# Time mix of an RWKV-like block: two pairs of PSUM banks swapped, the gate's mix half a slot and a product one slot earlier

## The chip, the cores and the metric

The kernel runs on one core of a Trainium2 chip. The metric is the device time of one execution in microseconds; for several executions the median is given.

## The reference, cut to what matters

Sixteen batches of 256 tokens with 512 features pass through four layers: a cross attention, a small cross attention, an RWKV-like block and another cross attention with an MLP. The change lies in the RWKV-like block, in its first half, the time mix:

```python
xa = _ln(x, ln1_w, ln1_b)
sx = jnp.concatenate([state[:, 1:2] - xa[:, :1], xa[:, :-1] - xa[:, 1:]], axis=1)
xxx = jnp.tanh((xa + sx * maa_x) @ maa_w1).reshape(b, l, 5, DM)
xxx = jnp.einsum('blfd,fde->blfe', xxx, maa_w2)
xm = xa[:, :, None] + sx[:, :, None] * (maa_stack + xxx)
xk, xw, xv, xr, xg = (xm[:, :, j] for j in range(5))
w = jnp.exp(-jnp.exp(time_decay + jnp.tanh(xw @ td_w1) @ td_w2)).reshape(b, l, h, s_)
r = (xr @ Wr.T).reshape(b, l, h, s_)
k = (xk @ Wk.T).reshape(b, l, h, s_)
v = (xv @ Wv.T).reshape(b, l, h, s_)
g = jax.nn.silu(xg @ Wg.T)
...
    out = jnp.einsum('bhi,bhij->bhj', r_t, u * a + s)
    s = a + w_t[..., :, None] * s
...
og = ((og - m) / jnp.sqrt(va + 1e-05)).reshape(b, l, e) * gn_w + gn_b
x1 = x + og * g @ Wo.T
```

The recurrence over `l` = 256 tokens is done for two tokens at a time, with 32 heads of 16 x 16 states. `z` in the kernel is `og * g`.

## The kernel before, in words

`time_mix` (line 735) runs one loop on each engine over 18 turns `c`. A turn has 16 slots, one for each unit of the recurrence of a batch; PE, ACT and DVE count 32 half slots `s`, POOL and SP count 16 slots `s`. In turn `c` three batches are worked on: the front part of batch `c` (normalised input, shift, mixes, projections), the recurrence of batch `c - 1`, and the tail of batch `c - 2` (group norm, product with the gate). Each engine has a queue in the order of the code; waits on semaphores tie the queues together, so an instruction that waits holds all that stands behind it on its engine.

The front part of a batch: PE transposes the normalised `xn` (L146), ACT writes `xaT` (L1082), DVE makes the difference `sx` (L1194) and the mixed input `xi` (L1613). PE's down-projection (L936) makes 160 rows in two banks; ACT puts their tanh into `C_tx` (L1091, L1092). Five up-projections `up(b, i, ...)` (L897, two banks each) follow, one for each of v, w, k, r and g in the order `ORDER`; behind each, DVE makes the mix, `(up + maa_stack) * sx`, into a `C_mix` tile (L1187, four instructions), and POOL adds `xaT` (L1328, counted by the signal `added`). Then PE projects: Wv, the decay, Wk, Wr, Wg (L885, L955, L964). The two halves of Wg go through a tanh on ACT (`C_th`, L1130) and are made into the gate `C_gT` by DVE (L1239).

The recurrence, unit by unit: SP loads `v` broadcast into `C_V` (L855), DVE multiplies it by k (L1260, the "product" below), POOL adds pairs of tokens (L1345), DVE scans (L1271), POOL multiplies by r (L1335), and PE's head sum (`reduce`, L997, four matmuls with `C_gather`) adds the unit into the bank `YB`. `YB` has two halves; a group of four units fills one of them. Two groups on, the head sum that starts a new accumulation waits for `yev`, the signal of DVE's eviction of y (`evict_y`, L1279, into `C_yT`). The eviction of the first half of a batch stands in DVE's half slot 20, and the head sum that waits for it in PE's half slot 21, ahead of Wr.

The tail: the mean of y (L1013), centring (L1285), square, variance (L1025), square root and reciprocal, whose spread over the heads PE writes into the banks `FB` (L1041, half slot 18), DVE's product into `C_zT` (L1300, half slot 19, signal `zn`), the scale on ACT (L1158, signal `zev`), and POOL's product with the gate (L1382, signal `z_made`), which SP stores.

Banks: `FA` and `FB` are pairs of PSUM banks that all of the front part and the tail take in turn; in the profile `vbank` is `FA` (and the pair for k), `bank` the others, `FB` among them. The tables `MIX_AT` (DVE half slot: which mix) and `ADD_AT` (POOL slot: which sum) set the places of the mixes and sums; index 4 is the gate's.

Quoted, the wait of the head sum and the order in a half slot of PE:

```python
if q == 0 and G % 2 == 0 and G:
    PE.wait_ge(*yev(G // 2))
...
done = units(c, s // 2, 2)
if done is not None and s % 2:
    reduce(done)
if c >= 2:
    tail(c - 2, s)
...
if c < B:
    front(c, s)
```

## Time and profile before

| | us |
|---|---|
| median of 3 runs | 4426.78 |
| lowest and highest of them | 4422.47, 4427.94 |
| the profiled execution's own time | 4419.5 |
| its span in the trace | 4417.8 |
| PE busy in the span | 3954.5 (90%) |
| DVE busy | 2566.4 (58%) |
| POOL busy | 2517.9 (57%) |
| ACT busy | 1756.8 (40%) |

The span is one execution on the chip, from the first instruction to the last. Busy times are sums over all stages, and each stage has a limit of its own. The loop of the time mix runs from about 1120 to 2460 us of the span. A line of a timeline gives start, duration, engine, line, operation, output and inputs, how many instructions are merged into it, and in brackets how long the engine had been idle before it and which instruction it waited for. Names lose their buffer numbers.

### The profile page before, as it was taken

How to read it: one execution, taken by the hardware profiler on the slowest of the kernel's cores; microseconds unless marked ns; L12 is line 12 of the kernel's file. 1: busy time of each engine (PE TensorE's matmuls, PEld its weight loads, DVE VectorE, ACT ScalarE, POOL GpSimd, SP SyncE). 2: the span in 40 equal slices, each digit the busy share in tenths (PEclk: the TensorE clock that was granted, in tenths of full speed). 3: DMA queues.
4: the chain of work that ended last, by engine and by line, in shares of the span. 5: the costliest groups of instructions: out<-in, count | busy, mean ns of one | idle time of the engine just before them, and what ended most of it. 6: DMA issues, size and time to landing. Idle time of an engine off the chain costs nothing. (4 is left out here: it accounts for less than half of the span.)

```text
span 4417.8 us, 68982 instructions
## 1 busy us (share of the span) xinstructions
PE 3954.5 (90%) x24992; PEld 3199.5 (72%) x24992; DVE 2566.4 (58%) x5804; ACT 1756.8 (40%) x4451; POOL 2517.9 (57%) x2106
## 2 busy tenths in 40 slices
PE   6999996999789998999987699969999987999999
PEld 5777775898566666666664588757777767999998
DVE  5777664343477778777787466556767753121211
ACT  4666664332122222222222333346666653333332
POOL 3776765111388888888888466537777761111110
PEclk9999998999788898888887799979999988999999
DMA  4555443322345444444444222154444423000000
GB/s 130 126 126 125 122 125 91 123 86 68 74 120 138 113 128 133 122 133 120 126 129 124 91 67 68 48 135 121 121 121 121 121 72 103 27 22 20 30 20 20
DMA packets 312930, 431.54 MB, mean 98 GB/s; under 512 B 69808, under 2 KB 217776, under 8 KB 312592
## 3 DMA queue, kind: packets, MB, share of 16 engines
q1 hardware_dynamic: 305680, 401.96, 34.6%
q0 software_dynamic: 6912, 25.17, 1.4%
q8 instruction: 200, 3.28, 0.3%
q14 instruction: 138, 1.13, 0.1%
HBM read 267.64 MB, written 58.72 MB: 74 GB/s over the span
## 5 line engine op out<-in xcount | busy, mean ns | idle before, releaser
L1335 POOL TENSOR_TENSOR C_V<-C_S,C_rT 128x1024 f32<-128x1024 f32 x256 | 552.1, 2157 | 129.3 <-DVE C_S L1271 128.8
L697 POOL TENSOR_SCALAR A_s<-A_s,A_rsum 128x256 f32<-128x256 f32 x512 | 473.7, 942 | 206.2 <-DVE A_rsum L670 204.2
L697 POOL TENSOR_SCALAR E_s<-E_s,E_rsum 128x256 f32<-128x256 f32 x512 | 473.3, 942 | 188.5 <-DVE E_rsum L670 188.5
L2009 DVE TENSOR_TENSOR F_hp_lo<-F_h,F_hp_hi 128x512 fp32r<-128x512 f32 x128 | 89.6, 700 | 465.3 <-ACT F_hp_hi L1974 465.2
L1271 DVE TENSOR_TENSOR_SCAN C_S<-bank,C_K 128x512 f32<-128x512 f32 x256 | 310.6, 1213 | 45.5 <-POOL C_K L1345 35.2
L491 ACT ACTIVATE E_s<-E_s,E_smin 128x256 f32<-128x256 f32 x512 | 256.1, 502 | 194.5 <-DVE E_smin L584 190.1
L491 ACT ACTIVATE A_s<-A_s,A_smin 128x256 f32<-128x256 f32 x512 | 256.0, 502 | 194.4 <-DVE A_smin L584 188.1
L1260 DVE TENSOR_TENSOR C_V<-C_V,vbank 128x1024 f32<-128x1024 f32 x256 | 307.7, 1202 | 13.9 <-DMA C_V<-act_vT 13.9
L1345 POOL TENSOR_TENSOR C_K<-C_V 128x508 f32<-128x508 f32 x256 | 276.0, 1078 | 54.5 <-DVE C_V L1260 54.4
L997 PE MATMUL bank<-C_V,C_gather 128*32 128x256 f32 x2048 | 188.4, 433 | 74.4 <-DVE C_yT L1279 50.6
L584 DVE CUSTOM_DVE_ANT_0 E_s<-vbank,E_mb 128x256 f32<-128x256 f32 x512 | 194.4, 416 | 53.9 <-PE vbank L374 53.7
L584 DVE CUSTOM_DVE_ANT_0 A_s<-vbank,A_mb 128x256 f32<-128x256 f32 x512 | 194.5, 416 | 43.8 <-PE vbank L374 42.4
L2042 POOL TENSOR_TENSOR F_aTp_lo<-F_aT,F_aTp_hi 128x1024 fp32r<-128x1024 f32 x16 | 38.4, 2398 | 314.9 <-ACT F_aTp_hi L1992 314.9
L117 PE MATMUL bank<-w_pj_hi,F_hp_lo 128*128 128x512 f32 x512 | 202.2, 395 | 0.0
L117 PE MATMUL bank<-w_pj_hi,F_hp_hi 128*128 128x512 f32 x512 | 202.2, 395 | 0.0
L117 PE MATMUL bank<-w_pj_lo,F_hp_hi 128*128 128x512 f32 x512 | 201.8, 394 | 0.0
L385 PE MATMUL bank<-ident,E_s 128*128 128x128 f32 x1024 | 162.9, 283 | 38.5 <-POOL E_s L697 26.4
L385 PE MATMUL bank<-ident,A_s 128*128 128x128 f32 x1024 | 160.3, 280 | 35.4 <-POOL A_s L697 26.8
L1328 POOL TENSOR_TENSOR C_mix<-C_mix,C_xaT 128x1024 f32<-128x1024 f32 x80 | 174.4, 2180 | 24.1 <-DVE C_mix L1187 24.1
L385 PEld LDWEIGHTS bank<-ident,E_s 128*128 128x128 f32 x1024 | 116.8, 143 | 87.4 <-POOL E_s L697 49.8
L385 PEld LDWEIGHTS bank<-ident,A_s 128*128 128x128 f32 x1024 | 116.6, 141 | 84.0 <-POOL A_s L697 56.5
L997 PEld LDWEIGHTS bank<-C_V,C_gather 128*32 128x32 f32 x2048 | 46.5, 113 | 159.7 <-issue 121.9
(402 smaller groups left out, 12407.3 us busy)
## 6 DMA issues: line engine op xcount, KB each, us to landing
C_V<-act_vT SPq DMA_DIRECT2D x256, 512.0 KB
A_Qs<-A_QKp_hi SPq DMA_DIRECT2D x128, 128.0 KB, 2.5
A_Ks<-A_QKp_hi SPq DMA_DIRECT2D x128, 128.0 KB, 2.5
E_Ks<-E_QKp_hi SPq DMA_DIRECT2D x128, 128.0 KB, 2.5
E_Qs<-E_QKp_hi SPq DMA_DIRECT2D x128, 128.0 KB, 2.5
A_raw<-in_ctx SPq DMA_DIRECT2D x16, 512.0 KB, 4.1
A_whole<-in_xT SPq DMA_DIRECT2D x16, 512.0 KB, 5.2
A_Qs<-A_QKp_lo SPq DMA_DIRECT2D x64, 128.0 KB, 2.6
```

Source lines behind the costliest of these rows:

```text
L117: ins = PE.matmul(out, lhs[x], rhs[y], start=first and i == 0 and j == 0, stop=last and i == n - 1 and j == 2)
L385: ins = PE.transpose(tb[:, kt * T + t * P:kt * T + (t + 1) * P], sm[h % NS][:, t, kt * P:(kt + 1) * P], ident[:, :])
L491: ins = ACTE.activation(sm[h % NS][:, t, :], sm[h % NS][:, t, :], ACT.Exp, scale=-1.0, bias=smin_t[:, t, h:h + 1], accum_out=ssum[:, t, h: ...
L584: DVE.tensor_tensor_reduce(out=sm[h % NS][:, t, :], in0=sb[h % 2][:, t * T:(t + 1) * T], in1=mb[b % 2][:, :], scale=1.0, scalar=FMAX, op0= ...
L697: POOL.tensor_scalar(sm[h % NS][:, t, :], sm[h % NS][:, t, :], rsum_t[:, t, h:h + 1], None, ALU.mult).then_inc(*normed.inc())
L997: ins = PE.matmul(YB[32 * j:32 * (j + 1), G % 2 * T:(G % 2 + 1) * T], gather[:, q, :], Vk[N % NV][:, j, :], start=q == 0, stop=q == QN - 1)
L1260: DVE.tensor_tensor(Vk[N % NV][:, :, :], Vk[N % NV][:, :, :], kb[g // 2][:, None, g % 2 * T:(g % 2 + 1) * T].broadcast_to([P, JQ, T]), ALU ...
L1271: DVE.tensor_tensor_scan(Sx[N % NX][:, :, :].rearrange("p j t -> p (j t)"), WB[:, :], Kp[N % NX][:, :, :].rearrange("p j t -> p (j t)"), 0 ...
L1328: POOL.tensor_tensor(mf[i % 3][:, :, :], mf[i % 3][:, :, :], xaT[:, :, 1:T + 1], ALU.add).then_inc(*added.inc())
L1335: POOL.tensor_tensor(Vk[N % NV][:, :, :].rearrange("p j (t e) -> p j t e", e=2), Sx[N % NX][:, :, :, None].broadcast_to([P, JQ, TP, 2]), r ...
L1345: POOL.tensor_tensor(Kp[N % NX][:, :, 1:TP], v[:, :, 0:T - 2:2], v[:, :, 1:T - 2:2], ALU.add).then_inc(*paired.inc())
L2009: DVE.tensor_tensor(hp[n % NH][1][:, :, :], hf[n % 2][:, :, :], hp[n % NH][0][:, :, :].bitcast(F32), ALU.subtract).then_inc(*lo_h.inc())
```

## The change

The down-projection goes into the banks `FB` in place of `FA`, the first up-projection into `FA` in place of `FB`, the second into `FB` in place of `FA`, and the waits for free banks follow: the down-projection waits for `xaT` (`xa_made`), the first up-projection for the two products with v of the batch before (`cv`, `pv`), and what waited for one of the first two mixes waits for the other. The gate's up-projection moves from PE's half slot 19 to 18, its mix from DVE's half slot 20 to 19, its sum from POOL's slot 11 to 10, and the product with z from POOL's slot 12 to 11. No instruction is added or taken away. Behind the edit in `front` the lines count one less than before.

```diff
--- before.py
+++ after.py
@@ -913,7 +913,7 @@
                         if c2 == 0:
                             PE.wait_ge(*g_made(2 * b + 1))
                         else:
-                            PE.wait_ge(*(centred(2 * (c - 2) + 1) if c >= 2 else mixed(10 * c + 1)))
+                            PE.wait_ge(*(centred(2 * (c - 2) + 1) if c >= 2 else mixed(10 * c + 3)))
                         for i in range(2):
                             ins = PE.matmul(to[0][:, i * T:(i + 1) * T], byhead[:, :], ruk_t[:, 2 * c2 + i, :], start=True, stop=True)
                         ins.then_inc(*cmm.inc())
@@ -921,7 +921,7 @@
                         if c2 == 0:
                             PE.wait_ge(*g_made(2 * b + 2))
                         else:
-                            PE.wait_ge(*(centred(2 * (c - 2) + 2) if c >= 2 else mixed(10 * c + 2)))
+                            PE.wait_ge(*(centred(2 * (c - 2) + 2) if c >= 2 else mixed(10 * c + 4)))
                         PE.matmul(to[1][:, 0:T], byhead[:, :], rk_t[:, 2 * c2:2 * c2 + 2, :].rearrange("p c t -> p (c t)"),
                                   start=True, stop=True).then_inc(*cpmm.inc())
 
@@ -930,19 +930,18 @@
                         if s == 0:
                             PE.wait_ge(*xi(b + 1))
                             for c, rows_ in ((0, P), (1, DM)):
-                                if b:
-                                    PE.wait_ge(*(pv(2 * b - 1) if c else cv(2 * b - 1)))
+                                PE.wait_ge(*xa_made(2 * b + c + 1))
                                 for q in range(KC):
-                                    ins = PE.matmul(FA[c][0:rows_, 0:T], w1[:, q, c * P:c * P + rows_], xi_t[:, q, :],
+                                    ins = PE.matmul(FB[c][0:rows_, 0:T], w1[:, q, c * P:c * P + rows_], xi_t[:, q, :],
                                                     start=q == 0, stop=q == KC - 1)
                             ins.then_inc(*w1mm.inc())
                         elif s == 2:
                             PE.wait_ge(*tx(b + 1))
-                            up(b, 0, FB, xa_made(2 * b + 1), xa_made(2 * b + 2))
+                            up(b, 0, FA, *([cv(2 * b - 1), pv(2 * b - 1)] if b else [xa_made(1), xa_made(2)]))
                         elif s == 3:
-                            up(b, 1, FA, tx(b + 1), tx(b + 1))
+                            up(b, 1, FB, tx(b + 1), tx(b + 1))
                         elif s == 6:
-                            up(b, 2, FA, mixed(10 * b + 3), mixed(10 * b + 4))
+                            up(b, 2, FA, mixed(10 * b + 1), mixed(10 * b + 2))
                         elif s in (8, 9):
                             c2 = s - 8
                             PE.wait_ge(*added(NMIX * b + 1))
@@ -950,7 +949,7 @@
                             plain_T(FA[c2], wv, mf[0], c2).then_inc(*mmp.inc())
                         elif s == 11:
                             PE.wait_ge(*added(NMIX * b + 2))
-                            PE.wait_ge(*(cv(2 * b) if b else mixed(10 * b + 1)))
+                            PE.wait_ge(*(cv(2 * b) if b else mixed(10 * b + 3)))
                             for q in range(KC):
                                 ins = PE.matmul(FB[0][0:DD, 0:T], td1[:, q, :], mf[1][:, q, :], start=q == 0, stop=q == KC - 1)
                             ins.then_inc(*tdmm.inc())
@@ -958,7 +957,7 @@
                             PE.wait_ge(*tdt(b + 1))
                             for c2 in range(2):
                                 if c2:
-                                    PE.wait_ge(*(pv(2 * b) if b else mixed(10 * b + 2)))
+                                    PE.wait_ge(*(pv(2 * b) if b else mixed(10 * b + 4)))
                                 for c in range(2):
                                     m = 2 * c2 + c
                                     ins = PE.matmul(FB[c2][:, c * T:(c + 1) * T], td2[:, 0, m * P:(m + 1) * P], tdt_t[:, :],
@@ -971,7 +970,7 @@
                             if b:
                                 PE.wait_ge(*kv(UN * (b - 1) + UN // 2))
                             plain_T(kb[0], wk, mf[2], 0).then_inc(*mmp.inc())
-                        elif s == 19:
+                        elif s == 18:
                             up(b, 4, FA, mixed(10 * b + 7), mixed(10 * b + 8))
                         elif s in (21, 22):
                             c2 = s - 21
@@ -1004,7 +1003,7 @@
                             PE.wait_ge(*yev(2 * (b + 1)))
                             for c2 in range(2):
                                 if c < B:
-                                    PE.wait_ge(*mixed(10 * c + 1 + c2))
+                                    PE.wait_ge(*mixed(10 * c + 3 + c2))
                                 elif c == B:
                                     PE.wait_ge(*r_made(2 * (B - 1) + c2 + 1))
                                 else:
@@ -1088,8 +1087,8 @@
                             ACTE.wait_ge(*w1mm(b + 1))
                             if b:
                                 ACTE.wait_ge(*w2mm(10 * b))
-                            ACTE.activation(tx_t[:, 0, :], FA[0][:, 0:T], ACT.Tanh)
-                            ACTE.activation(tx_t[0:DM, 1, :], FA[1][0:DM, 0:T], ACT.Tanh).then_inc(*tx.inc())
+                            ACTE.activation(tx_t[:, 0, :], FB[0][:, 0:T], ACT.Tanh)
+                            ACTE.activation(tx_t[0:DM, 1, :], FB[1][0:DM, 0:T], ACT.Tanh).then_inc(*tx.inc())
                         elif s in (9, 10):
                             c2 = s - 9
                             if b:
@@ -1175,7 +1174,7 @@
 
                 def dve_program():
                     def mix(b, i):
-                        f, bank = ORDER[i], FB if i == 0 else FA
+                        f, bank = ORDER[i], FB if i == 1 else FA
                         if i >= 3:
                             DVE.wait_ge(*(mmp(8 * b + 2) if i == 3 else tdmm(b + 1)))
                         elif b:
@@ -1299,7 +1298,7 @@
                                 DVE.wait_ge(*rbc(2 * b + c2 + 1))
                                 DVE.tensor_tensor(chunk2(zT, c2), chunk2(yT[b % 2], c2), as2(FB[c2]), ALU.mult).then_inc(*zn.inc())
 
-                    MIX_AT = {3: 0, 4: 1, 7: 2, 16: 3, 20: 4}
+                    MIX_AT = {3: 0, 4: 1, 7: 2, 16: 3, 19: 4}
                     for s in (17, 21, 28):
                         prepare(0, s)
                     for c in TURNS:
@@ -1355,7 +1354,7 @@
                         POOL.wait_ge(*pv(2 * b + c2 + 1))
                         POOL.tensor_tensor(second, second, pv_t[:, 2 * c2:2 * c2 + 2, :], ALU.add).then_inc(*cvp.inc())
 
-                    ADD_AT = {2: 0, 3: 1, 4: 2, 9: 3, 11: 4}
+                    ADD_AT = {2: 0, 3: 1, 4: 2, 9: 3, 10: 4}
                     norm_rstd(nst, 0, agg, nrm, rstd)
                     for c in TURNS:
                         for s in range(UN):
@@ -1377,7 +1376,7 @@
                                 POOL.tensor_tensor(wl2[c % 2][:, :, :], wl[:, :, 0:T:2], wl[:, :, 1:T:2], ALU.add).then_inc(*w_pair.inc())
                             if c + 1 < B and s == 9:
                                 norm_rstd(nst, c + 1, agg, nrm, rstd)
-                            if c >= 2 and s == 12:
+                            if c >= 2 and s == 11:
                                 POOL.wait_ge(*zev(c - 1))
                                 POOL.tensor_tensor(zT[:, :, :], zT[:, :, :], gT[c % 2][:, :, :], ALU.mult).then_inc(*z_made.inc())
                             if c < B and s == 13:
```

What stands in a row, in a turn with all three batches (buffer numbers shown). PE from the spread of the reciprocals to the first half of Wg, before:

```order
L1041 MATMUL bank6<-ident,C_sq 128x128 x4
L1041 MATMUL bank7<-ident,C_sq 128x128 x4
L997 MATMUL bank4<-C_V7,C_gather 32x256 x4
L897 MATMUL vbank<-C_tx,w_maa_w2b 128x256 x4
L997 MATMUL bank4<-C_V0,C_gather 32x256 x4
L885 MATMUL bank6<-C_mix0,w_Wr 128x256 x8
L885 MATMUL bank7<-C_mix0,w_Wr 128x256 x8
L997 MATMUL bank4<-C_V1,C_gather 32x256 x4
L885 MATMUL vbank<-C_mix1,w_Wg 128x256 x8
```

and now:

```order
L1040 MATMUL bank6<-ident,C_sq 128x128 x4
L1040 MATMUL bank7<-ident,C_sq 128x128 x4
L897 MATMUL vbank<-C_tx,w_maa_w2b 128x256 x4
L996 MATMUL bank4<-C_V7,C_gather 32x256 x4
L996 MATMUL bank4<-C_V0,C_gather 32x256 x4
L885 MATMUL bank6<-C_mix0,w_Wr 128x256 x8
L885 MATMUL bank7<-C_mix0,w_Wr 128x256 x8
L996 MATMUL bank4<-C_V1,C_gather 32x256 x4
L885 MATMUL vbank<-C_mix1,w_Wg 128x256 x8
```

The gate's up-projection (w_maa_w2b) has moved ahead of the head sum of C_V7; the head sum of C_V0 is the one that waits for the eviction of y, in both.

DVE from the second scan behind the reciprocal to the normalisation of the next batch, before:

```order
L1271 SCALAR_TENSOR_TENSOR C_S2<-bank5,C_K2 128x512
L1300 TENSOR_TENSOR C_zT<-C_yT0,bank6 128x512
L1300 TENSOR_TENSOR C_zT<-C_yT0,bank7 128x512
L1260 TENSOR_TENSOR C_V3<-C_V3,vbank 128x1024
L1279 TENSOR_TENSOR C_yT1<-bank4,C_cvT1 128x512
L1187 SCALAR_TENSOR_TENSOR C_mix1<-vbank,c_L2_xattn_maa_stack,C_sx 128x256 x4
L1271 SCALAR_TENSOR_TENSOR C_S0<-bank5,C_K0 128x512
L251 TENSOR_SCALAR C_xn<-C_x,C_agg,C_rstd 128x512 x2
```

and now:

```order
L1270 SCALAR_TENSOR_TENSOR C_S2<-bank5,C_K2 128x512
L1299 TENSOR_TENSOR C_zT<-C_yT0,bank6 128x512
L1299 TENSOR_TENSOR C_zT<-C_yT0,bank7 128x512
L1186 SCALAR_TENSOR_TENSOR C_mix1<-vbank,c_L2_xattn_maa_stack,C_sx 128x256 x4
L1259 TENSOR_TENSOR C_V3<-C_V3,vbank 128x1024
L1278 TENSOR_TENSOR C_yT1<-bank4,C_cvT1 128x512
L1270 SCALAR_TENSOR_TENSOR C_S0<-bank5,C_K0 128x512
L251 TENSOR_SCALAR C_xn<-C_x,C_agg,C_rstd 128x512 x2
```

The gate's mix (C_mix1) has moved ahead of a product (C_V3) and of the eviction of y (C_yT1).

POOL in the slots 10 to 12, before:

```order
L1335 TENSOR_TENSOR C_V1<-C_S2,C_rT1 128x1024
L1345 TENSOR_TENSOR C_K1<-C_V3 128x4x127
L1335 TENSOR_TENSOR C_V2<-C_S0,C_rT1 128x1024
L1345 TENSOR_TENSOR C_K2<-C_V4 128x4x127
L1328 TENSOR_TENSOR C_mix1<-C_mix1,C_xaT 128x1024
L1335 TENSOR_TENSOR C_V3<-C_S1,C_rT1 128x1024
L1345 TENSOR_TENSOR C_K0<-C_V5 128x4x127
L1382 TENSOR_TENSOR C_zT<-C_zT,C_gT0 128x1024
```

and now:

```order
L1334 TENSOR_TENSOR C_V1<-C_S2,C_rT1 128x1024
L1344 TENSOR_TENSOR C_K1<-C_V3 128x4x127
L1327 TENSOR_TENSOR C_mix1<-C_mix1,C_xaT 128x1024
L1334 TENSOR_TENSOR C_V2<-C_S0,C_rT1 128x1024
L1344 TENSOR_TENSOR C_K2<-C_V4 128x4x127
L1381 TENSOR_TENSOR C_zT<-C_zT,C_gT0 128x1024
L1334 TENSOR_TENSOR C_V3<-C_S1,C_rT1 128x1024
L1344 TENSOR_TENSOR C_K0<-C_V5 128x4x127
```

The gate's sum and the product with z have each moved ahead of one multiplication by r and one pair sum.

## Rows read from the trace of the kernel before

**Rows 1.** Stretches of twelve turns (1299.86 to 2259.16): busy of each engine.

```profile
sum 959.30, PE 881.71 PEld 615.08 DVE 757.43 ACT 244.30 POOL 823.59; mean PE 73.48 PEld 51.26 DVE 63.12 ACT 20.36 POOL 68.63
```

**Rows 2.** Waits, 1299.86 to 2338.29: engine, line, waited for: us, times, longest.

```profile
PE vbank L885 <- POOL C_mix L1328: 16.6, 12, 1.4
```

**Rows 3.** Timeline of PE, half slots 18 to 24 of one turn: start, duration.

```profile
2024.41 2.05 PE L1041 MATMUL bank<-ident,C_sq 128*128 128x128 f32 x16
2026.40 0.64 PE L997 MATMUL bank<-C_V,C_gather 128*32 128x256 f32 x8
2026.96 1.99 PE L897 MATMUL vbank<-C_tx,w_maa_w2b 32*128 32x256 f32 x8
2029.07 0.64 PE L997 MATMUL bank<-C_V,C_gather 128*32 128x256 f32 x8
2029.64 7.17 PE L885 MATMUL bank<-C_mix,w_Wr 128*128 128x256 f32 x32
...
2038.76 3.72 PE L885 MATMUL vbank<-C_mix,w_Wg 128*128 128x256 f32 x16 [1.38 <-POOL C_mix L1328]
```

**Rows 4.** Timeline of DVE, the same turn.

```profile
2025.68 1.51 DVE L1300 TENSOR_TENSOR C_zT<-C_yT,bank 128x512 f32<-128x512 f32 x2 [1.53 <-PE bank L1041]
2027.11 1.22 DVE L1260 TENSOR_TENSOR C_V<-C_V,vbank 128x1024 f32<-128x1024 f32 x1
2028.24 0.69 DVE L1279 TENSOR_TENSOR C_yT<-bank,C_cvT 128x512 f32<-128x512 f32 x1
2028.84 1.65 DVE L1187 SCALAR_TENSOR_TENSOR C_mix<-vbank,c_L_xattn_maa_stack,C_sx 128x256 f32<-128x256 f32 x4
2030.41 1.21 DVE L1271 TENSOR_TENSOR_SCAN C_S<-bank,C_K 128x512 f32<-128x512 f32 x1
...
2047.37 0.69 DVE L1239 SCALAR_TENSOR_TENSOR C_gT<-C_th,vbank 128x512 f32<-128x512 f32 x1 [1.41 <-ACT C_th L1130]
```

**Rows 5.** Timeline of POOL, the same turn.

```profile
2029.31 1.03 POOL L1345 TENSOR_TENSOR C_K<-C_V 128x508 f32<-128x508 f32 x1
...
2036.54 2.17 POOL L1328 TENSOR_TENSOR C_mix<-C_mix,C_xaT 128x1024 f32<-128x1024 f32 x1
```

**Rows 6.** Timeline of PE, half slot 21 of the turns 1, 8 and 15.

```profile
1232.23 1.08 PE L997 MATMUL bank<-C_V,C_gather 128*32 128x256 f32 x8 [7.15 <-DVE C_yT L1279]
1233.24 9.02 PE L885 MATMUL bank<-C_mix,w_Wr 128*128 128x256 f32 x32
...
1789.15 0.64 PE L997 MATMUL bank<-C_V,C_gather 128*32 128x256 f32 x8 [2.88 <-DVE C_yT L1279]
1789.71 8.86 PE L885 MATMUL bank<-C_mix,w_Wr 128*128 128x256 f32 x32
...
2350.41 1.08 PE L997 MATMUL bank<-C_V,C_gather 128*32 128x256 f32 x8 [4.76 <-DVE C_yT L1279]
2351.42 9.70 PE L885 MATMUL bank<-C_mix,w_Wr 128*128 128x256 f32 x32
```

**Rows 7.** Timeline of DVE, the product ahead of the eviction in those three turns.

```profile
1230.26 1.22 DVE L1260 TENSOR_TENSOR C_V<-C_V,vbank 128x1024 f32<-128x1024 f32 x1 [1.83 <-DMA C_V<-act_vT]
...
1787.18 1.22 DVE L1260 TENSOR_TENSOR C_V<-C_V,vbank 128x1024 f32<-128x1024 f32 x1 [0.56 <-DMA C_V<-act_vT]
...
2348.44 1.22 DVE L1260 TENSOR_TENSOR C_V<-C_V,vbank 128x1024 f32<-128x1024 f32 x1 [0.71 <-DMA C_V<-act_vT]
```

**Rows 8.** Timeline of PE, start of the next turn: down-projection, and head sum at half slot 5.

```profile
2056.72 3.59 PE L936 MATMUL vbank<-C_xi,w_maa_w 128*128 128x256 f32 x15 [2.07 <-DVE C_cvT L1222]
...
2068.72 1.08 PE L997 MATMUL bank<-C_V,C_gather 128*32 128x256 f32 x8 [2.99 <-DVE C_yT L1279]
```

**Rows 9.** Stretches: length, busy by engine, granted clock (PEclk), DMA share, GB/s.

```profile
2024.00:2066.00 42.00, 37.72 (x230) 26.72 (x223) 34.38 (x46) 9.22 (x25) 35.13 (x24) 1.00 0.57 159
2066.00:2074.00 8.00, 5.28 (x19) 3.31 (x20) 7.48 (x13) 0.00 (x0) 8.00 (x6) 0.57 0.38 133
...
2090.00:2102.00 12.00, 12.00 (x34) 8.03 (x34) 8.12 (x14) 7.53 (x13) 8.39 (x6) 0.51 0.42 106
```

## The prediction

> **What bounds the kernel now.** The change touches one stage, the time mix, so I read that stage. First the table of stretches: twelve turns of its loop, 959.3 us, are 79.9 us each, and in one of them PE is busy 73.5 us, POOL 68.6 and DVE 63.1 [rows 1]. No engine is full, so a turn is set by a loop of waits, and the next views have to show where it runs. The list of waits names one beside the moved work: PE's projections wait 16.6 us, 12 times, for POOL's sum of a mix [rows 2]. Then PE's timeline in one turn, half slots 18 to 24: reciprocals spread (L1041), head sum, up-projection of the gate, head sum, both halves of Wr, head sum, and then the first half of Wg after a wait of 1.38 us for POOL's C_mix [rows 3]. That wait is the only one in the block. The second Wg, the tanh on ACT and DVE's C_gT follow it; DVE waits 1.41 us for that tanh [rows 4], and the scans, the shift and the next turn's down-projection stand behind C_gT in DVE's order. So what starts Wg later or sooner moves the whole turn. POOL is 11 us short of full per turn [rows 1]: it can be late without setting the end.
>
> **What the change removes.** The gate's up-projection goes ahead of a head sum on PE, its mix ahead of a product and an eviction on DVE, its sum ahead of two instructions on POOL. The sum then ends long before Wg wants it: below, the product that POOL waits for ends at 2030.59, one pair sum (1.03) and the sum (2.17) follow [rows 5], so about 2033.9, against a Wg that starts at 2039.7 or later. The wait goes: -1.38 us in 12 turns, 16.6 us [rows 2, 3].
>
> **What it adds.** In the order before, DVE does zT, product, eviction of y, mix; now zT, mix, product, eviction. The head sum at half slot 21 is the first of a new accumulation in YB, and by its wait on `yev` it may not start before that eviction. Wr, Wg and all else on PE are queued behind it. Before, the eviction ended at 2028.24 + 0.69 = 2028.93 [rows 4] and the head sum began at 2029.07 [rows 3], 0.14 later, just as the up-projection ended: a tie. Now:
> - PE begins the up-projection where L1041 lets go, 2026.40, and ends it 1.99 later, 2028.39 [rows 3].
> - DVE sees a PE result about 0.25 us after its end: the first half of L1041's 2.05 us ends at 2025.43, zT starts at 2025.68 [rows 3, 4]. The second pair of the mix starts at 2028.64 and takes half of 1.65: 2029.46.
> - The product takes 1.13 from start to start [rows 4], to 2030.59; the eviction 0.69, to 2031.28; PE starts 0.14 later, at 2031.42.
>
> That is 2.35 us later than 2029.07. Of it 1.38 us is the wait that goes, so Wg starts 0.97 us later than before, and with it the turn: 12 x 0.97 = 11.6 us. Bounds: if the mix could follow zT without waiting for PE, the delay would be its own 1.57 us (2028.84 to 2030.41, start to start), 0.19 net; with the wait, 0.97. I take the upper, because PE cannot deliver sooner than its 1.99 us allow.
>
> In the three other turns PE already waits for the eviction, 7.15, 2.88 and 4.76 us [rows 6], and no wait on POOL goes away. There the mix costs 1.57 less what DVE waits before the product for its load, 1.83, 0.56 and 0.71 [rows 7]: 0, 1.0 and 0.9, together 1.9 us.
>
> **The clock.** The new wait makes PE idle for about 2.4 us between the gate's up-projection and Wr. In the three turns that already idle there, the Wr block that follows took 9.02, 8.86 and 9.70 us [rows 6] against 7.17 [rows 3]: 1.7 to 2.5 us more. The wait of 2.99 before another head sum stands in a stretch granted 0.57, while the block of [rows 3] ran at 1.00 [rows 8, 9]. On the other side a wait of 2.07 ahead of the down-projection [rows 8] lies in the stretch at 1.00. So per turn the bounds are 0 and 1.69 (the price after 2.88 us, the shortest of the three); 2.4 us is between 2.07 and 2.88, but the place and the neighbours are those of the three. I take 1.69 in 8 of 12 turns, 13.5 us; the ends are 0 and 20.3.
>
> The Trainium skill (TensorE: Matmul & The Clock Gate, "What's actually happening") says that the clock follows how busy the array has lately been and that activity releases the throttle; under "HAM oscillation" it describes waits between groups of matmuls after which the next group starts slow. By that rule alone all twelve turns would pay, 20.3 us where the sum above has 13.5. The trace agrees at the three turns, but not in 2090 to 2102, granted 0.51 with PE busy for all 12.00 us [rows 9].
>
> **What costs nothing.** The bank swap lets the down-projection start when xi is ready and not after C_cvT, up to 2.07 us sooner [rows 8]; what follows it waits in DVE's queue, which is busy from then until the eviction before the next head sum, and PE only waits longer there (2.99). Were that cover gone, up to 2 us a turn would come back. The mean of y now waits for the second mix instead of the first; that mix starts as the same eviction ends, and PE needs 1.08 us for its head sum first [rows 8], more than half a mix (0.8). The product with z one slot sooner frees C_gT from a wait on POOL, but C_gT's second half is held by the tanh [rows 4], and that by Wg. The store of z and the column of the next batch keep their places in SP's queue; the load ahead of the column waits for a head sum that is now about 2 us later, so the column leaves later by no more than about the shift of the turn.
>
> **Sum.** 11.6 + 1.9 + 13.5 = **+27.0 us**. Against the profiled execution, 4419.5 us, that is 4446.5; the median of the runs lies 7.3 above it, so I predict **4453.8 us**.
>
> **Rivals.**
> - *Faster: the eviction is not what holds PE.* If the head sum at half slot 21 has slack that the trace hides, only the wait on POOL goes: 4426.8 - 16.6 = 4410.2. For it: in 12 turns the trace names no wait of that head sum. Against: the tie within 0.14 us in those turns, and three turns in which PE does wait there. It decides if the new order lets the eviction end before about 2030.3, 1.38 after the old end. Chance 0.13.
> - *Same: the mix follows zT directly,* 12 x 0.19 + 1.9 = +4.2, 4431.0, and the clock stays up. It asks for up-projection results before zT is done. Chance 0.13.
> - *The clock doesn't answer:* 11.6 + 1.9 = +13.5, 4440.3. Speaks for it the 2.07 us wait without a dip. Chance 0.17.
> - *The clock answers in every turn,* as the rule above has it: +33.8, 4460.6; with the longest price, 2.53, in all twelve, 43.9, 4470.7. Chance 0.15 for the first, 0.04 for the second.
> - The forecast itself, a dip in part of the turns: 0.38.
>
> **How the numbers follow.** A measurement of this kernel can tell about 0.2% from no change, 8.9 us. The forecast, the silent clock, and the dip in all turns are slower by more than that: 0.74, of which I give 0.02 to "same" for a tenth of the silent case. "Same" holds the fourth case, 0.13, and that. "Faster" is the first rival, 0.13. The forecast's own range is 4440 to 4461. The range for 8 in 10 leaves out the faster rival and the longest dips: 4430 to 4464.
>
> **What would show it.** Right: in the changed kernel's waits PE's head sum waits some 2 us for C_yT in nearly every turn, the wait of Wg for POOL's C_mix is gone, C_gT no longer waits for zT, the turns are 81 to 83 us, and Wr's block is nearer 8.9 than 7.2 us in most turns. Wrong: turns of 78.5 us with no wait of the head sum for C_yT (the eviction did not matter), or turns of 81 with Wr at 7.2 (the clock did not answer), or a turn whose end is set by something that I cost at nothing: the column of the next batch, or POOL's products behind the earlier z.

## The result, and the profile after

The changed kernel takes 4442.91 us (median of 20 runs, 4434.93 to 4494.35) beside 4419.98 us for the kernel before (20 runs on the same chip): a ratio of 1.0061, 95% interval [1.0046, 1.0076], which is 20 to 34 us more. The ratio is one of means, 27 us; the medians lie 22.9 us apart. The forecast was slower by 27.0 us. The profiled execution took 4441.77 us, its span is 4440.0, 22.2 above the span before, and nearly all of that lies in the turns of the time mix.

Of the changed kernel, PE's timeline at half slots 18 to 24 of one turn. Lines below the diff's first edit are one less than before (L1040 was L1041, L996 was L997):

```profile
2046.62 2.05 PE L1040 MATMUL bank<-ident,C_sq 128*128 128x128 f32 x16
2048.60 1.99 PE L897 MATMUL vbank<-C_tx,w_maa_w2b 32*128 32x256 f32 x8
2050.52 0.64 PE L996 MATMUL bank<-C_V,C_gather 128*32 128x256 f32 x8
2053.38 0.64 PE L996 MATMUL bank<-C_V,C_gather 128*32 128x256 f32 x8 [2.22 <-DVE C_yT L1278]
2053.95 8.86 PE L885 MATMUL bank<-C_mix,w_Wr 128*128 128x256 f32 x32
...
2063.31 3.72 PE L885 MATMUL vbank<-C_mix,w_Wg 128*128 128x256 f32 x16
```

Beside [rows 3]: the head sum at half slot 21 now waits 2.22 us for the eviction, Wr behind it takes 8.86 us instead of 7.17, and Wg starts without a wait for POOL. DVE in the same turn, beside [rows 4]:

```profile
2047.89 1.51 DVE L1299 TENSOR_TENSOR C_zT<-C_yT,bank 128x512 f32<-128x512 f32 x2 [1.60 <-PE bank L1040]
2049.84 1.67 DVE L1186 SCALAR_TENSOR_TENSOR C_mix<-vbank,c_L_xattn_maa_stack,C_sx 128x256 f32<-128x256 f32 x4 [0.44 <-PE vbank L897]
2051.42 1.21 DVE L1259 TENSOR_TENSOR C_V<-C_V,vbank 128x1024 f32<-128x1024 f32 x1
2052.55 0.69 DVE L1278 TENSOR_TENSOR C_yT<-bank,C_cvT 128x512 f32<-128x512 f32 x1
...
2067.78 0.69 DVE L1238 SCALAR_TENSOR_TENSOR C_gT<-C_th,vbank 128x512 f32<-128x512 f32 x1 [2.58 <-ACT C_th L1129]
```

The mix waits 0.44 us for the up-projection, the eviction ends at 2053.24 and PE goes on 0.14 later, the same 0.14 as before. The windows of the changed kernel around that place (length, busy by engine, then granted clock, DMA share, GB/s):

```profile
2046.62:2051.00 4.38, 4.38 (x36) 3.42 (x32) 2.54 (x5) 1.57 (x4) 4.30 (x4) 1.00 0.52 126
2051.16:2053.38 2.22, 0.00 (x1) 0.03 (x1) 2.22 (x4) 0.35 (x1) 1.01 (x2) 1.00 0.50 122
2053.95:2062.81 8.86, 8.86 (x40) 7.25 (x40) 8.76 (x10) 0.70 (x2) 7.37 (x4) 0.81 0.52 127
```

PE is at 2.4 GHz before the wait, does nothing for 2.22 us, and the block of Wr that follows is granted 0.81 on the mean: part of it runs at the lower level. Now all twelve turns together, first of the kernel before and then of the changed one (same columns):

```profile
1299.86:2259.16 959.30, 881.71 (x4657) 615.08 (x4657) 757.43 (x1032) 244.30 (x565) 823.59 (x541) 0.88 0.48 126
```

```profile
1301.29:2284.01 982.72, 899.50 (x4657) 627.30 (x4656) 782.35 (x1032) 243.72 (x565) 826.01 (x542) 0.85 0.46 123
```

Twelve turns are 23.4 us longer. The number of matmuls is the same, and PE is busy 17.8 us longer with them and idle 5.6 us longer (83.22 against 77.59). Counted like this, three quarters of the difference are matmuls that run longer. Which ones can be read from the groups by line of PE in the same twelve turns (busy, mean ns of one, idle before it). Before:

```profile
L997 PE MATMUL bank<-C_V,C_gather 128*32 128x256 f32 x1536 | 137.9, 421 | 31.1 <-DVE C_yT L1279 29.8
L885 PE MATMUL vbank<-C_mix,w_Wg 128*128 128x256 f32 x384 | 89.3, 386 | 15.2 <-POOL C_mix L1328 15.2
L885 PE MATMUL bank<-C_mix,w_Wr 128*128 128x256 f32 x384 | 87.8, 388 | 0.0
L936 PE MATMUL vbank<-C_xi,w_maa_w 128*128 128x256 f32 x96 | 30.1, 469 | 25.9 <-DVE C_cvT L1222 25.9
```

and of the changed kernel:

```profile
L996 PE MATMUL bank<-C_V,C_gather 128*32 128x256 f32 x1536 | 136.5, 421 | 61.6 <-DVE C_yT L1278 61.6
L885 PE MATMUL bank<-C_mix,w_Wr 128*128 128x256 f32 x384 | 106.3, 446 | 0.0
L897 PE MATMUL vbank<-C_tx,w_maa_w2a 32*128 32x256 f32 x289 | 98.9, 495 | 16.6 <-ACT C_tx L1091 16.6
L885 PE MATMUL vbank<-C_mix,w_Wg 128*128 128x256 f32 x384 | 89.3, 386 | 0.0
L935 PE MATMUL bank<-C_xi,w_maa_w 128*128 128x256 f32 x96 | 23.9, 392 | 3.2 <-DVE C_xi L1612 3.2
```

Wr alone takes 18.5 us more. Of the other blocks all up-projections together take 12.4 us more and the down-projection 7.8 less. The waits nearly cancel: the head sums wait 31.8 us more, and the first up-projection, which now stands ready before its tanh, waits 16.6; Wg waits 15.2 us less and the down-projection 22.7 less.

### The profile page after: what moved, and what is told of

Its sections match the earlier page's. It is cut to its first block and busy times, and to the rows that moved or that the text cites. A ratio compares the mean times of both kernels' runs of the same rounds, so it can differ in the third digit from the quotient of the medians.

```text
span 4440.0 us, 68983 instructions
## 1 busy us (share of the span) xinstructions
PE 3974.7 (90%) x24992; PEld 3211.2 (72%) x24992; DVE 2591.6 (58%) x5804; ACT 1757.1 (40%) x4451; POOL 2522.8 (57%) x2106
## 5 line engine op out<-in xcount | busy, mean ns | idle before, releaser
L996 PE MATMUL bank<-C_V,C_gather 128*32 128x256 f32 x2048 | 185.8, 431 | 107.3 <-DVE C_yT L1278 82.9
L996 PEld LDWEIGHTS bank<-C_V,C_gather 128*32 128x32 f32 x2048 | 45.4, 113 | 199.4 <-issue 161.0
```

Source lines behind the costliest of these rows:

```text
L996: ins = PE.matmul(YB[32 * j:32 * (j + 1), G % 2 * T:(G % 2 + 1) * T], gather[:, q, :], Vk[N % NV][:, j, :], start=q == 0, stop=q == QN - 1)
```

## The experiments

The theory to test has two halves: the eviction of y, moved behind the gate's mix, makes PE wait (a wait that costs time by itself), and the idle PE loses its clock. Rivals are the other edits (swap, product with z), POOL's sum, and a turn that DVE's order lengthens whatever the clock does.

### The edits one by one

The first kernel has the bank swap of the diff and nothing else.

> The kernel before with the bank swap alone. Theory (the late eviction of y is the whole cost): within 0.2% of before (9 us either way), no wait of PE's head sum for C_yT beyond the 14 that the kernel before has, down-projection 1 to 2 us sooner after C_xi. Rival (the swap carries the slow-down, by another wait on the banks): slower by over 15 us, of the 23 to 27 measured. A third: the swap saves up to 2 us in each of 13 turns, 20 us or more faster.

Measured 0.9996 [0.9982, 1.0009]. The swap costs and gives nothing in time. Inside PE it does shift time; its twelve turns:

```profile
1303.07:2266.99 963.92, 896.49 (x4669) 624.74 (x4668) 760.55 (x1033) 245.18 (x567) 824.03 (x542) 0.86 0.46 125
```

PE is busy 14.8 us longer than before (some 5 of them are the 12 more matmuls that fall into this window) and idle 10.2 us less. The down-projection takes 7.8 us less and the up-projections 18.0 more, much as in the changed kernel. So longer matmuls are not a loss by themselves, and the 17.8 and 5.6 us above, which have the swap in them, are not the shares of the clock and of the waiting. Next, only the gate's move:

```diff
-                        elif s == 19:
+                        elif s == 18:
                             up(b, 4, FA, mixed(10 * b + 7), mixed(10 * b + 8))
-                    MIX_AT = {3: 0, 4: 1, 7: 2, 16: 3, 20: 4}
+                    MIX_AT = {3: 0, 4: 1, 7: 2, 16: 3, 19: 4}
-                    ADD_AT = {2: 0, 3: 1, 4: 2, 9: 3, 11: 4}
+                    ADD_AT = {2: 0, 3: 1, 4: 2, 9: 3, 10: 4}
```

> The kernel before with the gate's up-projection, its mix and its sum moved (PE half slot 18, DVE 19, POOL slot 10) and nothing else. Theory: slower by 20 to 35 us, the head sum at half slot 21 waits about 2.2 us for C_yT in 12 or more turns, Wr takes about 8.9 us behind it, the wait of Wg for POOL's C_mix is gone. Rival (the slow-down comes from the swap or from the product with z): within 9 us of before.

Measured 1.0084 [1.0053, 1.0114], so 23 to 50 us slower: the whole loss, and its interval overlaps that of the full change. In its trace too, Wr is slow behind the wait (a mean of 8.88 us in a turn) and 12 turns are 981.4 us. The third kernel moves only POOL's product with z (`s == 12` to `s == 11`).

> The kernel before with the product with z one slot sooner and nothing else. Theory: within 0.2% of before (9 us), DVE's C_gT waits for the tanh instead of POOL's zT. Rival (the 3.7 us that C_gT waited for zT in 13 places set the turn): faster by 10 to 25 us.

Measured 1.0002 [0.9988, 1.0017]. C_gT's wait for zT (43.4 us in twelve turns before) is gone from the list of waits and its wait for the tanh took its place, as forecast. The fourth has the third pair of the diff above (`ADD_AT`) alone; it is called `add_only` below, and the kernel with the gate's move `gate_only`.

> The kernel before with POOL's sum of the gate's mix one slot sooner and nothing else; PE's up-projection and DVE's mix stay where they were. Theory: the eviction stays where it was, so the head sum does not wait, Wr stays at 7.2 us, and the wait of Wg for C_mix (1.38 us, 12 turns) goes: faster by 10 to 17 us. Rival (POOL's later products, or the product with z, set the turn as soon as Wg is sooner): within 0.2% of before (9 us).

Measured 0.9979 [0.9967, 0.9991], 9 us faster: a little less than the 10 to 17 expected. Wg's wait for C_mix is gone. What is late next shows in its waits (engine, line, waited for: us, times, longest):

```profile
PE bank L997 <- DVE C_yT L1279: 38.7, 18, 4.8
DVE C_sx L1194 <- DMA C_xaT<-in_ctxT: 22.0, 11, 4.4
```

The next batch's column, which DVE's sx waits for, was late by 7.1 us in 6 turns before and is now late in 11; the head sum waits in 18 places instead of 15, for about the same time in all (38.7 us, 37.6 before). This kernel is also the one to hold `gate_only` against, as both have the earlier sum: by the medians of one series, 4448.50 and 4407.52, the moved mix and up-projection cost 41 us. The change shows what the sum leaves of that.

### Putting the eviction back

The change with `MIX_AT` of the gate back at half slot 20:

> The change with DVE's mix of the gate put back to half slot 20, behind the product and the eviction of y; PE's up-projection stays at half slot 18, POOL's sum at slot 10, the swap and the product with z stay. Theory (the eviction's place in DVE's order holds PE): the eviction now waits only for the head sum at half slot 19, which stands behind the up-projection, so the head sum at half slot 21 begins 3.5 to 3.8 us after the reciprocals are spread (2.67 before, 4.78 in the change) and waits about 1 us; 10 us faster to 15 us slower than before, depending on whether the clock falls after that shorter wait, and at least 8 us faster than the change. Rival (PE's own move or POOL's earlier sum costs the time): as slow as the change, 20 to 30 us above before.

Measured 0.9976 [0.9966, 0.9987], 11 us below before and 38 below the change. In one of its turns:

```profile
2024.55 2.05 PE L1040 MATMUL bank<-ident,C_sq 128*128 128x128 f32 x16
2026.53 1.99 PE L897 MATMUL vbank<-C_tx,w_maa_w2b 32*128 32x256 f32 x8
2028.45 0.64 PE L996 MATMUL bank<-C_V,C_gather 128*32 128x256 f32 x8
2029.99 0.64 PE L996 MATMUL bank<-C_V,C_gather 128*32 128x256 f32 x8 [0.91 <-DVE C_yT L1278]
2030.56 7.17 PE L885 MATMUL bank<-C_mix,w_Wr 128*128 128x256 f32 x32
```

One entry of a table on DVE undoes the whole loss. In this turn the head sum waits 0.91 us and Wr keeps its 7.17, but not in every turn: that wait is 0.90 or 0.91 us in twelve turns, and behind it Wr took 7.17 in nine of them and 8.44 to 8.51 in three, as here:

```profile
1315.17 0.95 PE L996 MATMUL bank<-C_V,C_gather 128*32 128x256 f32 x8 [0.90 <-DVE C_yT L1278]
1316.05 8.51 PE L885 MATMUL bank<-C_mix,w_Wr 128*128 128x256 f32 x32
```

With PE's up-projection back at 19 as well, what is left is the swap, the sum at slot 10 and the product with z at 11:

> The change with DVE's mix of the gate back at half slot 20 and PE's up-projection back at 19: what is left is the swap, POOL's sum at slot 10 and the product with z at slot 11. Theory: no new wait for the eviction, Wr at 7.2 us, no wait of Wg for C_mix: as the earlier sum alone, which was 9 us faster, or up to 17 us faster because C_gT does not wait for zT any more. Rival (the parts hinder each other): within 0.2% of before or slower.

Measured 0.9966 [0.9953, 0.9978], 15 us below before. This version beats both kernels, with no work added.

### Wait or clock

The change with four matmuls of no use (the trace counts eight) put into the wait:

```diff
                             done = units(c, s // 2, 2)
+                            if 2 <= c < B and s == 21:
+                                PE.wait_ge(*zn(2 * (c - 2) + 2))
+                                for k in range(KC):
+                                    PE.matmul(FB[0][:, 0:T], wr[:, k, 0:P], wr[:, k, T:2 * T], start=k == 0, stop=k == KC - 1)
                             if done is not None and s % 2:
                                 reduce(done)
```

> The change plus four matmuls of 128x128 weights by 256 columns on PE (1.8 us) into the bank that Wr overwrites, ahead of the head sum at half slot 21, where PE waits 2.2 us for the eviction in the change; their result is never read. Theory (the clock falls because PE is idle there): Wr takes 7.2 us and not 8.9, and 1.69 us in each of 13 turns come back, so 15 to 22 us below the change and 0 to 10 us above before. Rival (the wait itself costs, the clock's part is given back elsewhere): no more than 9 us below the change. A third: the clock does not depend on that gap, Wr stays at 8.9.

Measured 0.9986 [0.9974, 0.9998]: 33 us below the change. PE's timeline in one turn:

```profile
1694.35 2.05 PE L1040 MATMUL bank<-ident,C_sq 128*128 128x128 f32 x16
1696.33 1.99 PE L897 MATMUL vbank<-C_tx,w_maa_w2b 32*128 32x256 f32 x8
1698.25 0.64 PE L996 MATMUL bank<-C_V,C_gather 128*32 128x256 f32 x8
1699.62 1.99 PE L1051 MATMUL bank<-w_Wr 128*128 128x256 f32 x8 [0.73 <-DVE C_zT L1303]
1703.01 0.64 PE L996 MATMUL bank<-C_V,C_gather 128*32 128x256 f32 x8 [1.40 <-DVE C_yT L1282]
1703.58 7.17 PE L885 MATMUL bank<-C_mix,w_Wr 128*128 128x256 f32 x32
```

The head sum starts 6.68 us after PE leaves the reciprocals here, later than the 4.78 in the change, and yet Wr takes 7.17, in this turn and in the thirteen others with three batches: the eviction is as late as ever, and the loss is gone. PE is idle in this turn for 0.73 and 1.40 us, together nearly the 2.22 of the change, but with 2 us of matmuls between the two. The gain is larger than the 15 to 22 us expected, and other blocks run faster too: on the mean of twelve turns, both halves of Wk took 8.25 us where the change has 9.27, and the up-projections 12.47 where it has 13.00. The lateness is not shown to be free, though: the kernel with mix and up-projection put back, measured in the same series, is 9 us lower (0.9966 beside 0.9986; by the medians 12.7, 4400.53 beside 4413.19), at the edge of what the intervals tell apart. A control is the same insertion in the kernel before:

> The kernel before plus the same four matmuls ahead of the head sum at half slot 21, whose result is never read: a control, since PE waits there in only 3 of 15 turns. Theory (the matmuls help in the change because they fill the wait for the eviction): nothing to fill in most turns, so their 2 us delay Wr and Wg; same to 24 us slower. Rival (they raise the clock of the whole turn, whatever the wait): faster by 15 us or more, as in the change.

Measured 0.9982 [0.9967, 0.9997], 8 us faster: the theory's expectation was wrong here, and of the rival half came true. The matmuls delay the head sum there by 1.7 us or more. Against that, Wg's wait for POOL shrinks (6.0 us in twelve turns, 15.2 before), a matmul of Wk takes 419 ns on the mean instead of 457, one of the up-projections in `vbank` 432 instead of 483, and the mean granted clock of twelve turns rises from 0.88 to 0.91:

```profile
1304.88:2248.46 943.58, 867.19 (x4741) 608.59 (x4740) 752.19 (x1031) 242.14 (x563) 819.43 (x541) 0.91 0.48 128
```

PE is busy 14.5 us less than before although the added matmuls take 29.1, so the others (12 fewer of them lie in this window) take some 40 us less, while the turns are only 15.7 us shorter. The delay is outweighed here, not shown to cost nothing. The last test is about the same delay, but idle, in the kernel before:

```diff
                             done = units(c, s // 2, 2)
+                            if 2 <= c < B and s == 21:
+                                PE.wait_ge(*mixed(10 * c + 10))
```

> The kernel before with one wait more and nothing else: PE's head sum at half slot 21 also waits for DVE's mix of the gate, which ends about 1.6 us after the eviction of y. The order of DVE, POOL and PE stays; PE is merely idle about 1.6 us ahead of Wr, as in the change, and the 1.4 us that Wg waits for POOL's sum take that up, so that without the clock a turn would lose only some 0.2 us. Theory (idle time of PE ahead of Wr lets the clock fall, and that is the cost of the change): Wr 8.9 us in most turns, 15 to 27 us slower than before, where the same delay filled with matmuls was 8 us faster. Rival (the eviction's place on DVE and what stands behind it there is the cost): within 9 us of before, Wr at 7.2.

Measured 1.0077 [1.0063, 1.0091]: 34 us slower, with no instruction moved. One turn, and twelve turns by the view of windows:

```profile
1974.25 1.99 PE L897 MATMUL vbank<-C_tx,w_maa_w2b 32*128 32x256 f32 x8
1977.83 0.64 PE L997 MATMUL bank<-C_V,C_gather 128*32 128x256 f32 x8 [1.59 <-DVE C_mix L1189]
1978.40 8.86 PE L885 MATMUL bank<-C_mix,w_Wr 128*128 128x256 f32 x32
```

```profile
1301.43:2291.43 990.00, 917.99 (x4657) 635.56 (x4656) 764.58 (x1032) 244.09 (x565) 824.73 (x541) 0.84 0.46 122
```

Against the kernel before, PE is busy 36.3 us longer with the same 4657 matmuls and is idle 5.6 us less: the wait takes the place of others, and the whole loss is slower matmuls. Beside the control, a delay of 1.5 us in which PE is idle costs 34 us, and one of 1.7 us or more in which it works costs nothing on balance. But the theory holds in half of the turns only: the wait is 1.59 us in each of the fourteen turns with three batches, and Wr took 8.86 or 9.79 us in seven of them and 7.17 in the seven between, as here:

```profile
2062.51 0.64 PE L997 MATMUL bank<-C_V,C_gather 128*32 128x256 f32 x8 [1.59 <-DVE C_mix L1189]
2063.08 7.17 PE L885 MATMUL bank<-C_mix,w_Wr 128*128 128x256 f32 x32
```

From a slow Wr to the next Wr it is 84.7 us or more, from a quick one 81.5 or less. Other blocks are slow in both kinds of turn: the half of Wk ahead of the quick Wr above took 5.84 us, the one ahead of the slow Wr shown first 5.20, and 3.72 is its time at the full clock.

### Filling the other waits

The version that beat both, with two more pairs of such matmuls: ahead of the first up-projection (half slot 2, PE waits there for the tanh) and ahead of the head sum at half slot 5.

```diff
+                            if 2 <= c < B and s == 5:
+                                PE.wait_ge(*mixed(10 * c + 2))
+                                for k in range(2):
+                                    PE.matmul(FA[0][:, 0:T], wr[:, k, 0:P], wr[:, k, T:2 * T], start=k == 0, stop=k == 1)
...
                         elif s == 2:
+                            if b:
+                                PE.wait_ge(*cv(2 * b - 1))
+                                PE.wait_ge(*pv(2 * b - 1))
+                                for k in range(2):
+                                    PE.matmul(FA[0][:, 0:T], wr[:, k, 0:P], wr[:, k, T:2 * T], start=k == 0, stop=k == 1)
```

> The kernel with mix and up-projection of the gate put back (swap, earlier sum and earlier product with z stay), plus two matmuls (1 us) in each of two other waits of PE: for the tanh behind the down-projection, and for the eviction at half slot 5; their result is never read. Theory (waits of 1.2 to 2.9 us are what the clock falls after, here too): the up-projections and the mean behind them go from 13.1 and 3.7 us in a turn to about 12 and 3.1, and 10 to 25 us below the same kernel without them, so 25 to 40 us below before. Rival (only the wait ahead of Wr matters, or the fall moves to another place): within 9 us of the kernel without them.

Measured 0.9934 [0.9918, 0.9949], 29 us below before and 14 below the same kernel without them. The up-projections fell from 13.1 to 10.6 us in a turn and the mean from 3.6 to 2.7, more than expected, while Wr rose from 7.7 to 8.8: PE arrives earlier, and waits for the eviction at half slot 21. All three places, in the change:

> The change with the filling matmuls at half slots 2, 5 and 21. Theory: as the change with the one filling at 21, which was 6 us below before, and 10 to 25 us less by the other two places, so 15 to 30 us below before; what it stays above the kernel with two gaps filled and the mix put back is the price of the late eviction without its clock. Rival (the late eviction costs nothing by itself): level with that kernel within 5 us.

Measured 0.9921 [0.9906, 0.9936], and with mix and up-projection put back:

> The kernel with mix and up-projection put back (swap, earlier sum, earlier product with z stay) and the filling matmuls at half slots 2, 5 and 21. Theory: Wr goes from 9.3 to 7.7 us in a turn against the kernel with two places filled, where PE waited for the eviction at half slot 21 in most turns: 5 to 15 us less than that kernel, 0.9905 to 0.993 of before. Rival (the 2 us of matmuls only delay Wr): no less than the kernel with two places filled.

Measured 0.9926 [0.9913, 0.9939]. These two are level: once the clock is held, the late eviction has no price that can be measured, or none beyond that of the matmuls at half slot 21, which the second kernel pays where PE would not wait. The second did not come out below the kernel with two places filled by more than the intervals allow, although Wr fell from 8.8 to 7.2 us in a turn; the 2 us of matmuls may take that back. The first of the two, in its twelve turns:

```profile
1302.14:2236.44 934.30, 878.87 (x4856) 616.96 (x4855) 755.49 (x1036) 244.46 (x566) 819.85 (x541) 0.94 0.48 130
```

With 199 more matmuls PE is busy 2.8 us less than in the kernel before, and the turns are 25.0 us shorter.

## Why the prediction was right, and where its sum was not

Sign, size and place were right. Of the two terms of the 27.0 us the clock's was too small, and the runs do not settle the delay's, so that the total came so close is in part luck. The time forecast, 4453.8 us, is 10.9 above the measured median; 6.8 of that is the kernel before, which three runs put at 4426.78 and twenty at 4419.98.

- **Right: the chain and its delay.** The head sum begins 4.78 us after PE leaves the reciprocals (2053.38 less 2048.60) where it was 2.67 [rows 3]: 2.11 later, 2.35 forecast. The difference is the mix, which began with the first half of the up-projection at 2049.84 and did not wait again for the second. The wait of Wg is gone, its 1.38 us with it.
- **Mis-sized: the clock.** The step "I take 1.69 in 8 of 12 turns, 13.5 us" should have been all twelve: in each of them Wr went from 7.17 to 8.86, which makes the 20.3 given as the upper end (18.5 in the window above, where one turn was slow already). The Trainium skill (TensorE: Matmul & The Clock Gate, "HAM oscillation") describes longer waits than these, for DMA, after which the next group of matmuls starts slow. That all twelve turns would pay "by that rule alone" is thus more than the section says of a wait this short; the trace of the changed kernel has it so, after 2.22 us idle. Elsewhere the length of a wait did not settle it: behind 1.59 us Wr was slow in half of the turns, behind 0.91 in three of twelve. The 2.07 us of [rows 8], which I read as a wait without a dip, made me discount the clock, and that row is one turn of two kinds. In the same trace, a wait of 2.06 to 2.08 us was followed by a down-projection of 3.81 us in seven turns and of 5.45 in four. One of the four, and its window (granted 0.69):

```profile
1420.83 5.23 PE L936 MATMUL vbank<-C_xi,w_maa_w 128*128 128x256 f32 x15 [2.07 <-DVE C_cvT L1222]
```

```profile
1420.83:1426.28 5.45, 5.45 (x23) 3.29 (x24) 5.45 (x8) 0.73 (x2) 5.45 (x5) 0.69 0.51 147
```

- **Not settled: the delay as a cost of its own.** "12 x 0.97 = 11.6 us" sets a delay of 2.35 us against the 1.38 of Wg's wait. The runs show the two sides in total. The earlier sum alone gives 9 us, with the swap and the earlier product with z 15, where 16.6 was forecast. The moved mix and up-projection cost 42 us on top of that last kernel (1.0061 beside 0.9966), where 12 x 2.35 + 1.9 + 13.5 = 43.6 was forecast. How the 42 divide, the traces show only in one execution of each; the twelve turns of the kernel with both put back:

```profile
1292.10:2246.40 954.30, 884.14 (x4658) 616.15 (x4658) 768.19 (x1032) 244.90 (x565) 818.60 (x542) 0.86 0.47 127
```

Against it PE in the changed kernel is busy 15.4 us longer and idle 13.1 us longer, so slower matmuls and idle time are both there. With one place filled some 9 us are left, at the edge of the intervals; with three filled none can be measured, but there both kernels have the 2 us of matmuls at half slot 21. The 34 us of the added wait are all slower matmuls, in a kernel where Wg's wait could take up the delay. The 1.9 us for the three other turns did not come: the head sum waits there 6.04, 2.22 and 2.22 us, where it waited 7.15, 2.88 and 4.76.
- **Right: what was costed at nothing.** The swap alone is 0.9996, the product with z alone 1.0002. The cover of the swap held: the down-projection's wait fell by 22.7 us in twelve turns, and PE waits instead for the tanh (16.6) and at half slot 5 (2.9 us in a turn, 2.2 before).
- **Rivals.** "The eviction is not what holds PE" is false by the wait of 2.22 in every turn; but its 16.6 us for Wg's wait were there to be had in part, since the earlier sum alone gives 9. "The clock does not answer" is false by Wr at 8.86. "The clock answers in every turn" was the closest in mechanism; its +33.8 lies at the upper end of the 20 to 34 us measured. Turns at 81.9 us were inside the 81 to 83 named.

**Open:** why what PE does at half slot 21 also changes blocks far behind it (with the matmuls Wk is faster; with the added wait the up-projections in `vbank` take 105.5 us in twelve turns instead of 95.8), and why Wr escapes in half of the turns when only a wait is added. The runs show that it is so, not by what rule. How much of the 42 us the late eviction would cost without its clock is open as well.

## What to carry to other kernels

Look at each wait of PE for what follows it: a wait of 2 us ahead of a dense block can cost time through the block too (here 1.69 us of Wr behind 2.22 of waiting), and "same matmuls, more busy time" in two windows is the sign of slower matmuls. Whether they lose time only a run tells: the swap had them at no cost. When a result is wanted sooner, ask which eviction it overtakes on the engine in between; here POOL's sum could move forward without DVE's order moving at all, and that was 9 of the 15 us to be had. To tell a wait from its clock, keep the delay and change only whether the engine works in it, and hold both against a kernel that has neither.

## What the runs showed of the hardware that I had not expected

Matmuls whose result nobody reads made a kernel faster, even the one before, where PE waits at that place in few turns (0.9982), and with three waits filled the granted clock of twelve turns went from 0.88 to 0.94 and the kernel to 0.9921. Waits of one length were followed by the full clock in some turns and by a lower one in others: 2.07 us ahead of the down-projection, 1.59 and 0.91 ahead of Wr. In the changed kernel the turns, taken at one sum of POOL, became equal, twelve in a row between 81.7 and 81.9 us, where before they spread from 77.0 to 84.1; what locks them no run here shows.
